# Expert rows added onto the output by accumulating scatters, and gathered rows turned by transfers of SyncE's queue

### Which function is being tuned?

```python
x = x + tanh(g_xattn) * ssm(ctx_1024, layernorm(x))          # (4, 512, 512)
h = layernorm(x).reshape(2048, 512)
...
top_v, top_i = top_k(softmax(h @ router_weight.T), 2)
top_v = top_v / top_v.sum(-1)
combine = (one_hot(top_i, 8) * top_v[..., None]).sum(1)      # (2048, 8)
out = 0
for e in range(8):
    gate, up = split(h @ gate_up_proj[e].T)                  # 512 -> 2 x 352
    out = out + (silu(gate) * up @ down_proj[e].T) * combine[:, e:e + 1]
out = out + sigmoid(h @ shared_gate_w.T) * shared(h)
x = x + tanh(g_ffn) * out
```

### What was edited?

Three things are done otherwise. The gathered rows are turned by one transposing transfer of SyncE's queue for each tile, straight into the buffer from which TensorE reads, in place of eight TensorE transposes and ScalarE's copy. Each result row is multiplied by its weight in ScalarE's copy out of PSUM, and one accumulating scatter of GpSimd's queue for each tile adds the 128 rows onto the output in DRAM, in which the residual and shared rows have been stored; each scatter waits until the one before has landed. The result buffer, its filling, the two last gathers, VectorE's sums and the last stores are gone. For that the lists hold a weight beside each row's token, and the empty rows are given tokens of their own ("pads"), so that no token stands twice in one scatter, which takes two more groups of list matmuls and more small operations of VectorE.

```diff
-    base_dram = nc.dram_tensor("base_dram", [B, P, ET, DI], F32, kind="Internal").ap()
-    y_dram = nc.dram_tensor("y_dram", [NT * P, DI], F32, kind="Internal").ap()
+    out_rows = out.rearrange("b l n -> (b l) n")
...
-                    sp.dma_start(base_dram[b][:, m, :], row_tile(b, m)).then_inc(s["base_out"], 16)
+                    sp.dma_start(out[b, m * P:(m + 1) * P, :], row_tile(b, m)).then_inc(s["base_out"], 16)
...
-                    if u % 4 == 3:
-                        i = NT - 1 - (ET * 2 * b + u // 4)
-                        sp.dma_start(y_dram[i * P:(i + 1) * P, :], w_raw[i % CH][:, 0:DI]).then_inc(s["y_filled"], 16)
...
-            def store_y(i, slot):
-                sp.wait_ge(s["y_ok"], i + 1)
-                sp.dma_start(y_dram.rearrange("(t p) n -> t p n", p=P)[bass.ds(i, 1)].rearrange("t p n -> p (t n)"),
-                             yout[:, slot, :]).then_inc(y_out[slot], 16)
-
-
-            sp.wait_ge(s["y_filled"], 16 * NP * (B - 1))
-            sp.wait_ge(s["base_out"], 16 * ET * (B - 1))
-            sp.wait_ge(s["u_ready"], CH * B)
-            sp.wait_ge(s["experts_lo"], PIECES)
-            for t in range(2, TT - ET):
-                sp.dma_start(base_tile(t), base_dram[t // ET][:, t % ET, :]).then_inc(s["base_in"], 16)
-            with sp.Fori(0, NT // 2) as t:
-                store_y(2 * t, 0)
-                store_y(2 * t + 1, 1)
-            store_y(NT - 1, 0)
-
-            sp.wait_ge(s["edown_done"], NT)
-            for t in range(2):
-                sp.dma_start(base_tile(t), base_dram[0][:, t, :]).then_inc(s["late_in"], 16)
-            for n, t in enumerate(last_order):
-                sp.wait_ge(s["summed"], n // 2 + 1)
-                sp.dma_start(out[t // ET, (t % ET) * P:(t % ET + 1) * P, :], base_tile(t)).then_inc(s["out_done"], 16)
-            sp.wait_ge(s["out_done"], 16 * TT)
+            def turn_rows(i):
+
+                if i < 2:
+                    sp.wait_ge(s["u_ready"], CH * B)
+                else:
+                    sp.wait_ge(s["eu_ready"], i - 1)
+                sp.wait_ge(list_in[i % 2], 16 * (i // 2 + 1))
+                sp.dma_start_transpose(xgt[:, i % 2, :].rearrange("p (n r) -> p n r", n=2 * ET), xst[:, i % 2, :])\
+                    .then_inc(turned_in[i % 2], 16)
+
+            turn_rows(0)
+            turn_rows(1)
+            store_base(b)
+            for i in range(2, NT):
+                turn_rows(i)
+            sp.wait_ge(s["base_out"], 16 * ET * B)
...
+                cols = 2 * NT if g < PLACES else NT
                 for n in range(GROUP):
-                    last = pe.matmul(ps[1][:, 0:NT], by_row[:, g % 2, n, :], by_tile[:, g % 2, n, 0:NT],
-                                     start=(g == 0 and n == 0), stop=(g == 2 * TT // GROUP - 1 and n == GROUP - 1),
+                    last = pe.matmul(ps[1][:, 0:cols], by_row[:, g % 2, n, :], by_token[:, g % 2, n, 0:cols],
+                                     start=(g == 0 and n == 0), stop=(g == PLACES + PADS - 1 and n == GROUP - 1),
                                      skip_group_check=True)
+                    if g < PLACES:
+                        last = pe.matmul(ps[1][:, NT:2 * NT], by_row[:, g % 2, n, :], by_tile[:, g % 2, n, 0:NT],
+                                         start=False, stop=False, skip_group_check=True)
                 last.then_inc(s["list_ps"], 1)
...
-            def turn_x(i, slot, listed, first=False):
-                pe.wait_ge(list_in[slot], 16 * listed)
-                if not first:
-                    pe.wait_ge(s["xt_ok"], i)
-                rows = ps[0][:].bitcast(F16)
-                for n in range(2 * ET):
-                    last = pe.transpose(rows[:, n * P:(n + 1) * P], xst[:, slot, n * P:(n + 1) * P], ident16[:])
-                last.then_inc(s["xt_ps"], 1)
...
-                if not closing:
-                    turn_x(i + 1, 1 - slot, listed)
-                pe.wait_ge(s["xt_ok"], i + 1)
+                pe.wait_ge(turned_in[slot], 16 * turned)
...
-            def x_turned(i, slot):
-
-                act.wait_ge(s["xt_ps"], i + 1)
-                act.activation(xgt[:, slot, :], ps[0][:].bitcast(F16), ACT.Copy).then_inc(s["xt_ok"], 1)
...
-                act.activation(yout[:, slot, :], ps_y[slot][:], ACT.Copy).then_inc(s["y_ok"], 1)
+                if added is not None:
+                    act.wait_ge(y_out[slot], 16 * added)
+                act.activation(yout[:, slot, :], ps_y[slot][:], ACT.Copy, scale=listed_w[:, bass.ds(i, 1)])\
+                    .then_inc(s["y_ok"], 1)
...
+            def split_weights():
+
+                ve.tensor_scalar(whi[:], weight[:], WLIST, None, ALU.mult).then_inc(s["split_w"], 1)
+                ve.wait_ge(s["split_w"], 1)
+                ve.scalar_tensor_tensor(out=wlo[:], in0=weight[:], scalar=WLIST, in1=whi[:], op0=ALU.mult,
+                                        op1=ALU.subtract).then_inc(s["split_w"], 1)
+
+            def per_token(ap, cols):
+
+                return ap.rearrange("p (t o) -> p t o", o=1).broadcast_to([P, GROUP, cols])
+
+            def mark_places(g, row, tile, token_of, w_of=None):
+
+                i = g % 2
+                after(ve, s["list_ps"], g - 1)
+                ve.tensor_tensor(by_row[:, i], row_id[:].rearrange("p (o r) -> p o r", o=1).broadcast_to([P, GROUP, P]),
+                                 per_token(row, P), ALU.is_equal)
+                ve.tensor_tensor(by_tile[:, i, :, 0:NT], index[:, :, 0].rearrange("p (o i) -> p o i", o=1)
+                                 .broadcast_to([P, GROUP, NT]), per_token(tile, NT), ALU.is_equal).then_inc(s["tile_ok"], 1)
+                ve.wait_ge(s["tile_ok"], g + 1)
+                last = ve.tensor_tensor(by_token[:, i, :, 0:NT], by_tile[:, i, :, 0:NT], token_of, ALU.mult)
+                if w_of is not None:
+                    high, low = w_of
+                    ve.tensor_tensor(by_token[:, i, :, NT:2 * NT], by_tile[:, i, :, 0:NT], per_token(high, NT), ALU.mult)
+                    last = ve.tensor_tensor(by_tile[:, i, :, 0:NT], by_tile[:, i, :, 0:NT], per_token(low, NT), ALU.mult)
+                last.then_inc(s["hots_ok"], 1)
...
+                mark_places(g, rowf[:, k, here], tilef[:, k, here], per_token(tokenf[:, here], NT),
+                            (whi[:, k, here], wlo[:, k, here]))
...
+            def place_pads(g):
+
+                if g == PLACES:
+                    ve.wait_ge(s["pads_ok"], PAD_STEPS)
+                t = g - PLACES
+                mark_places(g, pad_row[:, :, t], pad_tile[:, :, t],
+                            tokenf[:, t:t + 1].rearrange("p (o i) -> p o i", o=1).broadcast_to([P, GROUP, NT]))
...
-            def combine(h, k):
-                for t in last_order[2 * h:2 * h + 2]:
-                    last = ve.scalar_tensor_tensor(out=base_tile(t), in0=y_of[k][:, t, :],
-                                                   scalar=weight[:, k, t:t + 1], in1=base_tile(t),
-                                                   op0=ALU.mult, op1=ALU.add)
-                last.then_inc(s["summed" if k else "first_sum"], 1)
...
+            def add_rows(i):
+
+                pool.wait_ge(s["y_ok"], i + 1)
+                if i == 0:
+                    pool.wait_ge(s["base_out"], 16 * ET * B)
+                else:
+                    pool.wait_ge(y_out[(i - 1) % 2], 16 * ((i + 1) // 2))
+                pool.indirect_dma_start(out_rows, rows(ap=listed[:, i:i + 1], axis=0), yout[:, i % 2, :], None,
+                                        compute_op=ALU.add).then_inc(y_out[i % 2], 16)
+
             for i in range(NT):
                 if i == 2:
                     load_piece(PIECES - 1)
                 if i >= 2:
-                    pool.wait_ge(s["xt_ps"], i - 1)
+                    pool.wait_ge(turned_in[i % 2], 16 * (i // 2))
                 pool.indirect_dma_start(xst[:, i % 2, :], None, x16_dram, rows(ap=listed[:, i:i + 1], axis=0))\
                     .then_inc(list_in[i % 2], 16)
-
-            pool.wait_ge(s["sorted_ok"], SORTED)
-            due = pool.value_load(stores_due[0:1, 0:1], min_val=16, max_val=16 * (NT // 2))
+                if i >= BEHIND:
+                    add_rows(i - BEHIND)
+            for i in range(NT - BEHIND, NT):
+                add_rows(i)
             for i in range(2):
-                pool.wait_ge(y_out[i], due)
-                pool.tensor_tensor(past_due[:, i:i + 1], eps[:], one[:], ALU.mult).then_inc(s["due_ok"], 1)
-            pool.wait_ge(s["due_ok"], 2)
-            for n, t in enumerate(last_order):
-                pool.indirect_dma_start(y_of[0][:, t, :], None, y_dram, rows(ap=sorted_pos[:, 0, t:t + 1], axis=0))\
-                    .then_inc(gathered[n // 2], 16)
-            pool.wait_ge(y_out[0], 16 * ((NT + 1) // 2))
-            pool.wait_ge(y_out[1], 16 * (NT // 2))
-            for n, t in enumerate(last_order):
```

(188 more changed lines are left out.)

### Where does the old version spend its time?

One profiled execution on the slowest core, in us unless ns is written; L12 is line 12 of the kernel. 1 busy time (PEld: TensorE's weight loads), 2 busy tenths in 40 slices (PEclk: granted clock), 3 DMA queues, 4 the chain that ended last, 5 costly groups with the idle time before them and its releaser, 6 DMA issues.

```text
span 1184.8 us, 14272 instructions
## 1 busy us (share of the span) xinstructions
PE 1022.0 (86%) x4608; PEld 507.2 (43%) x4609; DVE 833.8 (70%) x1112; ACT 613.7 (52%) x868; POOL 513.3 (43%) x268
## 2 busy tenths in 40 slices
PE   7456577799999999999999998888998999999960
PEld 4112122444443544444444443453445666666630
DVE  6899998889998679998679999427673222222253
ACT  4664425677765567674738766423353334334320
POOL 0376661377880347892147887111011111111255
PEclk9698878599999799999889999979998999999985
DMA  5365531353321454432335342539444222222358
GB/s 201 122 223 184 182 130 45 116 195 129 124 93 63 133 184 138 154 109 78 106 97 196 134 138 86 194 111 388 162 164 140 83 89 80 79 89 85 100 179 283
DMA packets 56512, 165.55 MB, mean 140 GB/s; under 512 B 7616, under 2 KB 8128, under 8 KB 55440
## 3 DMA queue, kind: packets, MB, share of 16 engines
q1 hardware_dynamic: 48192, 132.96, 32.5%
q0 software_dynamic: 8272, 31.99, 8.4%
HBM read 134.26 MB, written 36.96 MB: 145 GB/s over the span
## 4 chain that ended last, share of the span: by engine, by line
PE 61%; DVE 19%; issue 8%; ACT 6%; DMA 4%; POOL 2%; DVEq 0%; POOLq 0%; SPq 0%; ACTq 0%
PE ps_gu L670 13%; PE acc L802 12%; PE acc L611 10%; PE acc L692 8%; PE ps_gu L827 6%; DVE land L1293 5%; DVE land L1282 4%; PE ps L632 2%; DVE w L1303 2%; PE ps_gu L580 2%; DVE land L1207 2%; DVE land L1303 2%; POOL land L1754 2%; PE ps L790 2%; ACT L1018 1%
## 5 line engine op out<-in xcount | busy, mean ns | idle before, releaser
L1680 POOL TENSOR_TENSOR land<-land 128x1024 f32<-128x1024 f32 x124 | 372.2, 3008 | 211.5 <-DVE land L1267 97.2
L670 PE MATMUL ps_gu<-xh,wup 128*128 128x512 f16 x704 | 219.6, 382 | 17.4 <-ACT mbuf L1018 11.5
L1293 DVE TENSOR_TENSOR_SCAN land<-ps,land 128x512 f32<-128x512 f32 x192 | 223.4, 1203 | 0.4
L611 PE MATMUL acc<-w,ident 128*128 128x512 f32 x384 | 186.7, 609 | 8.6 <-DVE w L1303 8.6
L976 ACT ACTIVATE ps<-land,amat 128x512 f32<-128x512 f32 x192 | 129.7, 687 | 109.0 <-DVE land L1293 108.6
L802 PE MATMUL acc<-land,wup 128*128 x936 | 154.7, 316 | 0.0
L670 PE MATMUL ps_gu<-xl,wup 128*128 128x512 f16 x352 | 134.2, 381 | 0.0
L1303 DVE TENSOR_TENSOR w<-land 128x1024 f32<-128x1024 f32 x96 | 129.6, 1350 | 6.0 <-PE acc L611 4.4
L611 PE MATMUL acc<-land,ident 128*128 128x512 f32 x128 | 80.2, 765 | 61.1 <-DVE land L1303 60.9
L1739 POOL DMA_INDIRECT xst<-x_dram,listed x39 | 38.7, 993 | 200.3 <-PE ps L790 199.7
L670 PEld LDWEIGHTS ps_gu<-xh,wup 128*128 128x128 f16 x704 | 69.1, 98 | 122.8 <-issue 48.4
(11 more groups left out here) (199 smaller groups left out, 1543.0 us busy)
## 6 DMA issues: line engine op xcount, KB each, us to landing
land<-bc_dram SPq DMA_DIRECT2D x32, 1024.0 KB, 5.4
wup<-up_split SPq DMA_DIRECT2D x44, 512.0 KB, 3.4
y_dram<-wdown SPq DMA_DIRECT2D x39, 256.0 KB, 2.0
w<-w_raw SPq DMA_DIRECT2D x11, 768.0 KB, 6.3
wdown<-down_split SPq DMA_DIRECT2D x32, 256.0 KB, 2.7
land<-x_up POOLq DMA_DIRECT2D x10, 704.0 KB, 8.1
y_dram<-w_raw SPq DMA_DIRECT2D x24, 256.0 KB, 3.7
up_split<-wup SPq DMA_DIRECT2D x11, 512.0 KB, 2.7
```

The lines of the kernel that those rows point to most:

```text
L611: last = pe.matmul(acc[:, e, :], ident[:], slots[:, e % 2, n, :], start=False, stop=(n == 1 and u >= SL - ET), skip_group_check=True)
L670: last = pe.matmul(bank[:], wup[:, slot, at:at + P], rhs[:, k, :], start=(n == 0), stop=(n == UPS // 2 - 1), skip_group_check=True)
L1293: ve.tensor_tensor_scan(st[:, e % 2, n, :], ps[n], dbu[:, e % 2, n, :], 0.0, ALU.mult, ALU.add).then_inc(s["scan_n"], 1)
L1680: pool.tensor_tensor(dbu[:, e % 2, :, :], du[:, e:e + 1, :].broadcast_to([P, 2, L]), bc[:, t % 2, 0:2, :], ALU.mult).then_inc(s["dbu_ready ...
```

### How long did it take before?

| | before |
|---|---|
| median of three runs (lowest to highest) | 1186.2 us (1185.58 to 1187.29) |
| the profiled execution: its own time, its span | 1186.63 us, 1184.8 us |
| TensorE busy (share of the span) | 1022.0 us (86%) |
| VectorE busy | 833.8 us (70%) |
| ScalarE busy | 613.7 us (52%) |
| GpSimd busy | 513.3 us (43%) |
| busy share of TensorE in 960 to 1120 us, granted clock | 100%, 1.00 |
| DMA share in the same stretch | 0.24 to 0.29 |
| last matmul ends | 1145.81 us after the span's start |

### What was expected?

TensorE was taken to bound the expert stage, with a chain of gathers, sums and stores at the end. 1186 - 17 (transposes) - 33 (end) + 2 (lists) gave about 1138 us, with contention 1140 us; range 1128 to 1186.

### Did it help?

The edit saved 3.5% of the run time.

The changed kernel takes 1146.04 us (median of four runs, 1139.69 to 1147.89) against 1186.48 us of the kernel before beside it: 40.4 us less, a ratio of 0.965 with a 95% interval of 0.961 to 0.969. The execution that was profiled is one of the longer ones: 1147.85 us, with a span of 1146.0 us.

What follows compares the result with a forecast made beforehand.

Steps and rivals of the forecast that it cites:

- The pace: Expert stage: the eight transposes, 0.45 us of each 6.30 us tile, leave TensorE's order; 38 x 0.45 = 17 us saved.
- The transfers come in time: Expert stage: a turning transfer lands in about 5 us, within about 7.8 us of TensorE's other work.
- The scatter chain keeps up: Expert stage: scatters before the last are done in time if each takes less than a tile's 5.85 us.
- way to end slower: Expert stage: turning transfer or scatter chain sets 7.3 us a tile; 57 us go back, about 1195 us; slower given 0.22.
- The lists: List building: two more groups and more matmuls in each cost TensorE some 2 us more; VectorE's list work about the same.
- The end: Behind ScalarE's last copy: 38.4 us become one scatter's issue and landing, estimated at 5 us, saving about 33 us.
- contention: Whole kernel: a little contention lifts the forecast from about 1138 us to 1140 us.

### Why the forecast of a faster kernel held, and which of its terms was off

The kernel became 40.4 us faster, 1186.5 to 1146.0, for two reasons that add up: TensorE's turning work (0.45 us for each tile of 128 rows) left a stage that TensorE alone paces, which became 15.8 us shorter, and the end behind the last result, a chain of gathers, sums and stores of 38.4 us, became one scatter and a drain of GpSimd, 14.9 us together. With the scatters alone, TensorE's transposes kept, the kernel took 1161.6 us (22.9 less); with the turning transfers alone, results still stored, gathered and summed, 1168.0 (16.5 less); the sum, 39.4, is the whole within the runs' spread (40.1 us for both in the same set of runs).

- **The pace: right.** The forecast took the 0.45 us of transposes out of each tile, 17 us in all, since TensorE had no gap there. A tile went from 6.30 to 5.86 us, and the stage became 15.8 us shorter. The missing microsecond lies mostly at the opening: before, the first 36 matmuls with eight transposes took 6.00 + 0.45 + 1.79 = 8.24 us, and after, the same 36 matmuls alone took 8.24 us, as the granted clock rose later (0.81 over 902 to 906 us, 0.97 before). In a second profile of the changed kernel, with 1.00 there, they took 7.22 us.
- **The transfers come in time: right.** They were put at 5 us against 7.8 us of other work. They land in 4.7 us beside the scatters and in 3.0 us without them; the growth does not reach TensorE, which has no gap from 960 to 1120 us. Of the transposing transfers the Trainium skill says, in "Advanced Engine Details and Errata", section "X-Bar Transpose (TRN2)", that they are as fast as regular ones. In time to landing the run with the turning transfers alone agrees, with 256 KB turned in 3.0 us between the 2.0 us of a store and the 3.3 us of a gather of that size. They are not light on the DMA engines, though: added beside the same stores and gathers, they raised the DMA share from 0.26 to 0.54.
- **The scatter chain keeps up: right until the last tile, and narrowly.** A scatter lands in 4.9 us and its successor may start only then; the tile's 5.86 us leave under 1 us, and at the end 0.75 us passed from a landing to the next issue. The forecast's way to end slower, a transfer or scatter chain that sets a pace of 7.3 us for a tile, did not come.
- **The lists: right in size.** The matmuls that build the tiles' lists of tokens and weights were to cost TensorE 2 us more. Its last shared product, which they stand beside, ends 1.6 us later (894.04 against 892.48). Counted from its first product behind the last landing of the shared expert's weights (817.33 against 817.66), the difference is 1.9 us, and 1.6 in the second profile. Where the experts start, 0.5 us is left of it, as the first tile's turning is gone from there.
- **The end: wrong in size, the term that was off.** 38.4 us were to become 5 and became 14.9, so 23.5 us were saved and not 33. The forecast priced one scatter from its issue to its landing at 5 us, which was right (4.7 us). It left out two things, one in front and one behind. In front, it held that the scatters before the last one are done in time as long as each takes less than a tile; but the last scatter waits for the one before it: the last tile has no next tile's gate and up products beside it, so its result comes 3.2 us after the one before (copies at 1127.22 and 1130.43), not 5.86, and the scatter chain, which had kept up so far, is behind by 2.0 us, with 0.75 us more to the issue. Behind, GpSimd runs a closing drain of 7.09 us once its last scatter has landed (1138.69 to 1145.79), and the program ends only after it. The parts, 2.0 + 0.75 + 4.7 + 7.1 and some 0.4 us around the drain, make the 14.9 us. When the last five scatters were left out, the drain was as long (7.13 us) but lay under TensorE's work, and the span ended 0.2 us behind its last copy; the kernel took 1131.8 us. The drain stands behind the landing because the changed kernel has GpSimd wait for the landing first. Before the change, without such a wait, it began while gathers were still being issued and ended 3.7 us behind the last one's landing. Whether the end would be shorter without GpSimd's wait was not tried.
- **The forecast of 1140 us** was 6 us below the median of 1146.0, and 8 below the profiled execution (1147.85 us), whose rows give the terms. The end was 10 us dearer than its term and the pace gave a microsecond less; against these stood 2 us allowed for contention, of which the stage shows none, and 1.5 of the 2 us for the lists, which did not reach the experts' start. That these made up for a third of the missed end was luck.

On the wait in front of the last scatter: the Trainium skill, "DMA: Bandwidth & Descriptors", section "Rules for kernel authors", says that an accumulating transfer reads its target and writes it later, that a write which lands in between is lost, and that one is to wait for the earlier transfer's semaphore. Here the wait for the scatter before cost 2.0 us, once, at the end; the kernel was not run without it.

### What carries over to other kernels?

When work leaves an engine that has no gap, price it at that engine's own time for it, here 0.45 us for each tile. Then check that the transfers which take it over land within the pace: here they took 3.0 to 4.9 us in 5.86, and cost TensorE nothing; what happens beyond the pace was not tried. When the end of a kernel is rebuilt, walk the new last steps one by one: what the last transfer waits for, its landing, and what the engine that issued it still does behind the landing. Look there beyond the busy time: the drain is in none of the page's groups of busy time, and showed only as a span that ends long after the last landing.

### What did the runs show of the hardware?

- GpSimd's closing drain took 7.09 us in all three profiles that end with its accumulating scatter (two of the changed kernel, one of it with TensorE's transposes put back), and 7.13 us where the last scatter landed some 20 us before the end. In all four it stands behind GpSimd's own wait for its last scatter. Before the change it ran from 1158.73, beside the last gathers, to 1183.95, which is 3.7 us behind the last gather's landing and 0.9 us before the end of the span.
- An accumulating scatter of 128 rows of 2 KB occupies GpSimd for 1.59 us at the issue and lands 4.9 us behind it, against 0.98 and 4.5 us for a gather of as many bytes beside it. With the scatters in place of result stores the other transfers take longer: the turning transfer 4.7 us in place of 3.0, the gather 4.5 in place of 3.3; the scatter itself takes 4.9 us with or without the turning transfers. These are medians of seven or eight transfers.
